# A 32-pass delta-rule scan on one core: products in one row, a solve beside the inversion, diagonal blocks packed by DMA

## The chip, the cores and the metric

The kernel runs on one core of a Trainium2 chip. The metric is the device time of one execution in microseconds, lower is better. A core has TensorE (PE) for matrix products, VectorE (DVE), ScalarE (ACT), GpSimd (POOL) and SyncE (SP), whose only work here is to issue transfers; the engines run their own instruction streams and wait for each other through semaphores.

## The reference

Two transformer layers with adaptive norms, each with an attention and a mixture of experts. Only the first layer's attention is touched: a gated delta rule over T = 256 tokens, for B = 8 sequences, H = 8 heads and M = 8 modes per head, keys and values 64 wide.

```
def step(S, inp):
    q_t, k_t, v_t, b_g, b_beta = inp
    S = S * jnp.exp(b_g)[..., None, None]
    kv = jnp.einsum('mbhk,mbhkv->mbhv', k_t, S)
    dv = (v_t[None] - kv) * b_beta[..., None]
    S = S + k_t[..., :, None] * dv[..., None, :]
    o_t = jnp.einsum('mbhk,mbhkv->mbhv', q_t, S)
    return (S, o_t)
_, ys = jax.lax.scan(step, S0, (qt, kt, vt, gt, bt))
o = jnp.einsum('tmbhv,hm->bthv', ys, mode_w)
```

## The kernel before

`program` runs the phases one after another. `phase_l0_pairs` holds the scan. It makes 32 passes, one for each pair of heads (HP = 4) and sequence (8). In a pass the 256 tokens are cut into NC = 4 chunks of C = 64, two heads side by side on 64 partitions each. The scan inside a chunk is turned into a triangular system: `products` (TensorE) makes the chunk's key-key and key-query products, `decayed` (VectorE) weights them into `pn`, and the 32x32 diagonal blocks of the systems (4 chunks x 8 modes for each quarter of the partitions) are collected in `diag`, a part of the buffer `tmp`, and inverted together on VectorE by `invert`: a transpose, then steps j = 1 to 30 of two small operations each, then a transpose back into `zt`. Then, chunk after chunk, `right_side`, `solve` with the upper block, `carry`, `solve` with the lower block and `state_step` run on TensorE, and between each two ScalarE copies the result out of PSUM (`chunk`: copies to `r`, `w`, `r`, `w`).

Two passes are interleaved in one body: `cur` is solved while `nxt` is prepared (its products, and its inversion at the end of the body), and `after` is projected. The order is the order in which each engine's `body` is written. TensorE does chunks 0 and 1 of `cur` first, which need the inversion that the body before ended with; then products of `nxt` in turns with chunk 2 of `cur`; then chunk 3 while VectorE inverts. Chunk 3's right side needs the state that `state_next(it, 2)` makes on VectorE, and `gated` on VectorE takes the finished output before TensorE's last product of the body. Before, `pack_diagonals` on ScalarE copies the diagonal blocks, 4 copies for chunks 0 and 1, and 4 for chunks 2 and 3; each waits for `decayed` of its chunks and for the second `rotate_sum` (`xr_done`), since `diag` lies in `tmp`. Of the phases ahead, two loads serve below: line 289 loads one block of weights, 64 KB to 128 partitions, with nothing in flight; line 294 loads the mode logits, each transfer 256 runs of 32 bytes. A transfer of prefixes (line 556) is 512 runs of 768 bytes. SyncE issues `load_decays` and `load_prefixes` for the pass after next. `drive` unrolls two bodies in a loop of three turns and two bodies behind it, for each of 4 pairs of heads, and one body ahead of all in which there is no `cur`.

## Time and profile before

| | |
|---|---|
| median of 3 runs | 3769.75 us (3768.24 to 3771.94) |
| the profiled execution | 3767.49 us, span 3765.6 us |
| TensorE busy | 2639.7 us, 70% |
| VectorE busy | 2517.2 us, 67% |
| ScalarE busy | 950.8 us, 25% |
| mean granted TensorE clock | 0.734 of full |

Busy shares are averages over all phases. No engine is busy throughout, so the time of the scan is read from the order in which the engines wait for each other inside one pass, on the timelines.

### The profile page before, as it was taken

Reading aid. Unit: us, or ns where it says so; the run is one execution under the profiler, and the core shown is the slowest. Engines: PE = TensorE matmul, PEld = TensorE weight load, DVE = VectorE, ACT = ScalarE, POOL = GpSimd, SP = SyncE. Lnnn points to the kernel's source line nnn. Section 1 sums busy time; section 2 is a strip of 40 time slices with the busy share of each in tenths; the row PEclk is TensorE's granted clock in tenths of the full one; section 3 lists DMA queues with packets and bytes.
Section 4 is the critical chain, followed back from the end, with each engine's and each line's share of the span. In section 5 each row is a group of like instructions: output and inputs, shape, how many; then the busy total and the mean of one; then the engine's idle time right before and its main releaser. Section 6 shows DMA issues by size and latency. Waiting matters only on the chain. (4 is left out here: it accounts for less than half of the span.)

```text
span 3765.6 us, 84621 instructions
## 1 busy us (share of the span) xinstructions
PE 2639.7 (70%) x36732; PEld 1970.7 (52%) x36732; DVE 2517.2 (67%) x3652; ACT 950.8 (25%) x1371; POOL 5.7 (0%) x29
## 2 busy tenths in 40 slices
PE   2167777777777777777777777777765799943188
PEld 1056556665665566656555666566554344432166
DVE  4767777776677777766777777677773555545944
ACT  1123322222232222222332222223221122211011
POOL 0000000000000000000000000000000000000000
PEclk6577767777776667777776777677766899966589
DMA  1401101120110012000100210101100355400055
GB/s 28 131 21 30 22 21 25 29 48 21 21 30 22 21 27 54 21 21 22 30 22 21 49 27 21 21 21 30 21 2 2 77 124 122 108 10 0 0 195 176
DMA packets 68653, 159.49 MB, mean 42 GB/s; under 512 B 8032, under 2 KB 48624, under 8 KB 56192
## 3 DMA queue, kind: packets, MB, share of 16 engines
q1 hardware_dynamic: 68304, 154.19, 16.4%
q8 instruction: 298, 4.88, 0.5%
q14 instruction: 51, 0.42, 0.0%
HBM read 145.06 MB, written 9.11 MB: 41 GB/s over the span
## 5 line engine op out<-in xcount | busy, mean ns | idle before, releaser
L683 PE MATMUL pW<-pair_r,pair_zt 32*32 32x64 f32 x8192 | 384.0, 261 | 484.5 <-DVE pair_zt L992 292.9
L683 PEld LDWEIGHTS pW<-pair_r,pair_zt 32*32 32x32 f32 x8192 | 338.7, 136 | 562.0 <-issue 556.9
L932 DVE TENSOR_TENSOR pair_pn<-pS,pair_dd 128x512 f32<-128x512 f32 x256 | 176.8, 691 | 538.5 <-PE pS L626 538.5
L848 ACT ACTIVATE pair_tmp<-pair_pn 32x512 f32<-32x512 f32 x256 | 279.4, 1092 | 470.2 <-DVE pair_xr L925 372.1
L626 PE MATMUL pS<-pair_xr 64*64 64x128 f32 x4096 | 367.0, 342 | 20.1 <-DVE pair_xr L925 18.7
L983 DVE TENSOR_TENSOR pair_tmp<-pair_blk 128x30 f32<-128x30 f32 (+14 forms) x960 | 317.0, 330 | 34.3
L989 DVE TENSOR_TENSOR pair_blk<-pair_blk,pair_tmp 128x30 f32<-128x30 f32 (+14 forms) x960 | 318.3, 332 | 32.0
L626 PEld LDWEIGHTS pS<-pair_xr 64*64 64x64 f32 x4096 | 315.2, 177 | 34.7 <-issue 31.8
L698 PEld LDWEIGHTS pR<-pair_w,pair_pn 32*32 32x32 f32 x4096 | 169.5, 136 | 168.0 <-issue 168.0
L720 PE MATMUL pO<-pair_pn,pair_w 64*64 64x64 f32 x4096 | 198.8, 267 | 25.3 <-ACT pair_w L836 24.9
L720 PEld LDWEIGHTS pO<-pair_pn,pair_w 64*64 64x64 f32 x4096 | 190.7, 181 | 30.7 <-issue 30.7
L698 PE MATMUL pR<-pair_w,pair_pn 32*32 32x64 f32 x4096 | 191.4, 261 | 14.7
L832 ACT ACTIVATE pair_w<-pW 128x512 f32<-128x512 f32 x128 | 76.4, 597 | 484.1 <-PE pW L683 484.1
L708 PE MATMUL pW<-pair_w,pair_kn 64*64 64x64 f32 x3072 | 162.3, 283 | 50.6 <-ACT pair_w L836 50.6
L655 PE MATMUL pR<-pair_iw,pair_vt 64*64 64x512 f32 x512 | 175.7, 766 | 26.7 <-issue 26.7
L690 PE MATMUL pR<-pair_r,identf 32*32 32x512 f32 x512 | 188.8, 824 | 0.0
L1296 DVE TENSOR_TENSOR e_c<-e_c,e_s 128x512 f32<-128x512 f32 x128 | 88.5, 692 | 149.2 <-ACT e_s L1272 149.2
L708 PEld LDWEIGHTS pW<-pair_w,pair_kn 64*64 64x64 f32 x3072 | 150.6, 192 | 63.1 <-issue 63.1
L834 ACT ACTIVATE pair_r<-pR 128x512 f32<-128x512 f32 x128 | 76.4, 597 | 330.6 <-PE pR L698 330.6
L836 ACT ACTIVATE pair_w<-pW 128x512 f32<-128x512 f32 x128 | 76.4, 597 | 293.8 <-PE pW L683 293.8
L925 DVE TENSOR_TENSOR pair_xr<-pair_xr,pair_tmp 128x2048 f32<-128x2048 f32 x64 | 146.3, 2286 | 1.1
L919 DVE TENSOR_TENSOR pair_tmp<-pair_xn,pair_sin 128x2048 f32<-128x2048 f32 x64 | 146.2, 2284 | 0.0
(354 smaller groups left out, 3926.7 us busy)
## 6 DMA issues: line engine op xcount, KB each, us to landing
pair_arow<-rows_a SPq DMA_DIRECT2D x64, 512.0 KB, 6.2
e_c<-comb SPq DMA_DIRECT2D x64, 512.0 KB, 6.1
pair_grow<-rows_g SPq DMA_DIRECT2D x64, 384.0 KB, 5.4
e_gr<-gates SPq DMA_DIRECT2D x16, 1024.0 KB, 6.3
e_w<-in_fc SPq DMA_DIRECT2D x32, 256.0 KB, 2.8
e_sr<-slotrows SPq DMA_DIRECT2D x16, 512.0 KB, 8.3
e_w<-in_moe SPq DMA_DIRECT2D x33, 192.0 KB, 2.3
pair_cos<-tab_cos SPq DMA_DIRECT2D x16, 256.0 KB, 9.5
```

The costliest lines, as they stand in the source:

```text
L626: last = mm(ps[hs, i, m, :, :], x[:, 1, :], x, start=True, stop=True)
L655: last = mm(pr[hs, :, :].rearrange("p m v -> p (m v)"), vt[p][hs, C * c:C * c + C], iw[hp % 2][hs, :, :].rearrange("p m v -> p (m v)"), st ...
L683: last = mm(pw[rs, m, :], zt[p][rs, c * M + m, :], r[rs, m, :], start=True, stop=True)
L690: last = mm(pr[rs, :, :].rearrange("p m v -> p (m v)"), k.identf[rs, rs], r[rs, :, :].rearrange("p m v -> p (m v)"), start=True, stop=False)
L698: last = mm(pr[Q[g][1], m, :], pn[p][Q[g][0], 1, m, C * c + CB:C * c + C], w[Q[g][0], m, :], start=False, stop=(m == M - 1))
L708: last = mm(pw[hs, m, :], kn[p][hs, c, m, :], w[hs, m, :], start=True, stop=True)
L720: last = mm(po[hs, 0, C * c:C * c + C], w[hs, m, :], pn[p][hs, 0, m, C * c:C * c + C], start=(c == 0 and m == 0), stop=(m == M - 1))
L848: last = cp(by_block[rs, cs, :, :], src[:, cs, :, CB * q:CB * q + CB], ACT.Copy)
L925: v.tensor_tensor(xr[p][:, :, :, ts], xr[p][:, :, :, ts], tmp[:, :, :, :], ALU.add)\
L932: v.tensor_tensor(pn[p][:, :, ms, C * c:C * c + C].rearrange("p a m t -> p m a t"), ps[:, i, :, :, :], bc(dd[:, ms, c, :], 2, 2), ALU.mult ...
L983: v.tensor_tensor(o, blk[:, j + 1:CB, j:j + 1].broadcast_to([P, later, j]), blk[:, j:j + 1, 0:j].broadcast_to([P, later, j]), ALU.mult)\
L989: v.tensor_tensor(blk[:, j + 1:CB, 0:j], blk[:, j + 1:CB, 0:j], o, ALU.add)\
```

## The change

It reorders the middle of a body on TensorE and VectorE, moves `state_next(it, 2)` and `gated` inside the inversion, and replaces the 8 ScalarE copies of a pass by 16 transfers from `pn` to `diag` on SyncE's queue. `diag` now holds a block's elements contiguously, and the first transpose of the inversion reads it through a strided view. `half` counts the passes of one parity, for the two semaphores `packed0` and `packed1`.

```diff
+        diag = spare[:, 0:CB * CB].rearrange("p (n t) -> p n t", t=CB)
         outer = spare[:, CB * CB:2 * CB * CB]
 
...
-                def body(it, p, cur, nxt, after):
+                def pack_diagonals(n, p, pair):
+
+                    sp.wait_ge(S("pn_done"), n * 8 + 4 * pair + 4)
+                    sp.wait_ge(S("xr_done"), n * 2 + 2)
+                    stand(sp)
+                    for g in range(2):
+                        for q in range(2):
+                            for c in (2 * pair, 2 * pair + 1):
+                                sp.dma_start(diag[Q[g][q], c * M:c * M + M, :],
+                                             pn[p][Q[g][q], 1, :, C * c + CB * q:C * c + CB * q + CB])\
+                                    .then_inc(S(f"packed{p}"), 16)
...
                         load_decays(*after)
+                    if nxt is not None:
+                        pack_diagonals(nx, 1 - p, 0)
+                        pack_diagonals(nx, 1 - p, 1)
...
                     if nxt:
                         products(nx, np_, 0, 0)
                         products(nx, np_, 0, 1)
-                    if cur:
-                        out_pairs(it, p, 1)
-                    if nxt:
                         products(nx, np_, 1, 0)
                         products(nx, np_, 1, 1)
                         turn_keys(nx, np_, 0)
                     if cur:
+                        out_pairs(it, p, 1)
+                    if nxt:
+                        products(nx, np_, 2, 0)
+                        turn_keys(nx, np_, 1)
+                        products(nx, np_, 2, 1)
+                        products(nx, np_, 3, 0)
+                        turn_keys(nx, np_, 2)
+                        products(nx, np_, 3, 1)
+                    if cur:
                         right_side(it, p, hp, 2)
                         out_state(it, p, 2)
                     if nxt:
-                        turn_keys(nx, np_, 1)
+                        gate_value(nx, np_, nxt[1])
                     if cur:
                         solve(it, p, 2, 0)
-                    if nxt:
-                        products(nx, np_, 2, 0)
-                    if cur:
                         carry(it, p, 2)
-                    if nxt:
-                        products(nx, np_, 2, 1)
-                        turn_keys(nx, np_, 2)
-                    if cur:
                         solve(it, p, 2, 1)
-                    if nxt:
-                        products(nx, np_, 3, 0)
-                    if cur:
                         state_step(it, p, 2)
-                    if nxt:
-                        products(nx, np_, 3, 1)
-                    if cur:
                         out_pairs(it, p, 2)
-                    if nxt:
-                        gate_value(nx, np_, nxt[1])
                     if after:
                         project(it + 2, p, after[1], isinstance(after[0], int))
                     if cur:
...
-
-                    act.wait_ge(S("pn_done"), n * 8 + 4 * pair + 4)
...
-                        for q in range(2):
-                            rs = Q[g][q]
-                            src = pn[p][rs, 1, :, :].rearrange("p m (c t) -> p c m t", c=NC)
-                            last = cp(by_block[rs, cs, :, :], src[:, cs, :, CB * q:CB * q + CB], ACT.Copy)
-                    last.then_inc(S("packed"), 1)
...
                         chunk(it, 1)
+                    if cur:
+                        right_early(it, 2)
                     if nxt:
-                        pack_diagonals(it + 1, 1 - p, 0)
+                        gate_value(it + 1, 1 - p)
                     if cur:
-                        chunk(it, 2)
-                    if nxt:
-                        pack_diagonals(it + 1, 1 - p, 1)
-                        gate_value(it + 1, 1 - p)
+                        chunk_rest(it, 2)
...
-                def invert(n, p, between):
-
-                    dve.wait_ge(S("packed"), n * 2 + 2)
-                    v.transpose(blk[:, :, :], diag).then_inc(S("turned"), 1)
+                def invert(n, p, done, early, late):
+
+                    dve.wait_ge(S(f"packed{p}"), 256 * done)
+                    v.transpose(blk[:, :, :], diag.rearrange("p n t -> p t n")).then_inc(S("turned"), 1)
                     dve.wait_ge(S("turned"), n + 1)
                     v.memset(blk[:, :, :].rearrange("p t s -> p (t s)")[:, 0:CB * CB:CB + 1], 1.0)
...
+                        if early and j == 10:
+                            early()
+                        if late and j == 27:
+                            late()
                         v.tensor_tensor(blk[:, j + 1:CB, 0:j], blk[:, j + 1:CB, 0:j], o, ALU.add)\
                             .then_inc(S("cleared"), 1)
                         dve.wait_ge(S("cleared"), n * (CB - 2) + j)
                     v.transpose(zt[p][:, :, :].rearrange("p n t -> p t n"), blk[:, :, :]).then_inc(S("inverted"), 1)
...
                         fade(it, p, 1)
                         state_next(it, 1)
                     if nxt:
-                        decayed(nx, np_, 0)
-                        decayed(nx, np_, 1)
+                        decayed(nx, np_, 0, 0)
                         rotate_sum(nx, np_, 1)
+                        decayed(nx, np_, 0, 1)
+                        decayed(nx, np_, 1, 0)
+                        decayed(nx, np_, 1, 1)
                         keys(nx, np_, 0)
+                        decayed(nx, np_, 2, 0)
                         keys(nx, np_, 1)
-                        decayed(nx, np_, 2)
+                        decayed(nx, np_, 2, 1)
+                        decayed(nx, np_, 3, 0)
                         keys(nx, np_, 2)
-                        decayed(nx, np_, 3)
+                        decayed(nx, np_, 3, 1)
                     if cur:
                         fade(it, p, 2)
-                        state_next(it, 2)
                     if nxt:
                         scale_by_prefix(nx, np_)
-                        finish = (lambda: gated(it)) if cur else (lambda: None)
-                        invert(nx, np_, finish)
+                        invert(nx, np_, half + 1, (lambda: state_next(it, 2)) if cur else None, (lambda: gated(it)) if cur else None)
                     elif cur:
+                        state_next(it, 2)
                         gated(it)
                     if cur:
                         add_out(it, cur[0])
```

TensorE's stream from the first `turn_keys` of the body on, before (pS are the products, pK the turned keys, pR and pW the right sides and solves, pO the outputs; a number with x counts matrix products):

```order
L638 MATMUL pK<-identf,pair_xr 64x64 x16
L652 ISA
L655 MATMUL pR<-pair_iw,pair_vt 64x512 x2
L660 MATMUL pR<-pair_st,pair_xr 64x64 x16
L668 MATMUL pO<-pair_xr,pair_st 64x64 x16
L632 ISA
L638 MATMUL pK<-identf,pair_xr 64x64 x16
L683 MATMUL pW<-pair_r,pair_zt 32x64 x16
L619 REGISTER_ALU
L621 REGISTER_ALU
L626 MATMUL pS<-pair_xr 64x128 x8
L690 MATMUL pR<-pair_r,identf 32x512 x2
```

and after:

```order
L653 MATMUL pK<-identf,pair_xr 64x64 x16
L735 MATMUL pO<-pair_pn,pair_w 64x64 x16
L634 REGISTER_ALU
L636 REGISTER_ALU
L641 MATMUL pS<-pair_xr 64x128 x8
L647 ISA
L653 MATMUL pK<-identf,pair_xr 64x64 x16
L636 REGISTER_ALU
L641 MATMUL pS<-pair_xr 64x128 x8
L636 REGISTER_ALU
L641 MATMUL pS<-pair_xr 64x128 x8
L647 REGISTER_ALU
```

The products of chunks 2 and 3 stood between the steps of `cur`'s chunk 2 (the pR and pW rows); now they stand in one row with the turned keys, and chunk 2 begins behind them.

SyncE's stream in one body, before (`pair_arow` are the decays, `pair_grow` the prefixes):

```order
L551 ISA
L551 DMA pair_arow<-rows_a 64x2048
L551 ISA
L551 DMA pair_arow<-rows_a 64x2048
L556 ISA
L556 DMA pair_grow<-rows_g 64x8x192
L556 ISA
L556 DMA pair_grow<-rows_g 64x8x192
```

and after:

```order
L551 ISA
L551 DMA pair_arow<-rows_a 64x2048
L551 ISA
L551 DMA pair_arow<-rows_a 64x2048
L562 ISA
L563 ISA
L568 DMA pair_tmp<-pair_pn 32x8x32 x8
L562 REGISTER_ALU
L568 DMA pair_tmp<-pair_pn 32x8x32 x8
```

The transfers into `pair_tmp`, the packing, stand between the two loads that were there, 8 for chunks 0 and 1 and 8 for chunks 2 and 3.

VectorE's stream after the change, at step j = 10 of the inversion, and at step j = 27:

```order
L980 TENSOR_TENSOR pair_tmp<-pair_blk 128x210
L983 REGISTER_ALU
L948 TENSOR_TENSOR pair_st<-pair_faded,pW 128x512
L988 TENSOR_TENSOR pair_blk<-pair_blk,pair_tmp 128x21x10
```

```order
L980 TENSOR_TENSOR pair_tmp<-pair_blk 128x108
L983 REGISTER_ALU
L960 TENSOR_TENSOR pair_og<-pO,pair_gt 128x256
L988 TENSOR_TENSOR pair_blk<-pair_blk,pair_tmp 128x4x27
```

`state_next` (into `pair_st`) stood ahead of the inversion and now stands in step 10; `gated` (into `pair_og`) stood in step 16 and now stands in step 27.

## Rows read from the trace of the kernel before

**Rows 1.** The page, costliest groups: line, engine, form, xcount | busy us, mean ns | idle before.
```profile
L925 DVE TENSOR_TENSOR pair_xr<-pair_xr,pair_tmp 128x2048 f32<-128x2048 f32 x64 | 146.3, 2286 | 1.1
```

**Rows 2.** Timeline of VectorE, one pass: start us, length us, line, form, [idle before <-releaser].
```profile
1121.68 1.24 DVE L977 STREAM_TRANSPOSE pair_blk<-pair_tmp 128x1024 f32<-128x1024 f32 x1
...
1129.19 0.38 DVE L989 TENSOR_TENSOR pair_blk<-pair_blk,pair_tmp 128x210 f32<-128x210 f32 x1
...
1134.39 0.43 DVE L963 TENSOR_TENSOR pair_og<-pO,pair_gt 128x256 f32<-128x256 f32 x1
...
1143.41 0.27 DVE L989 TENSOR_TENSOR pair_blk<-pair_blk,pair_tmp 128x108 f32<-128x108 f32 x1
...
1145.23 1.91 DVE L992 STREAM_TRANSPOSE pair_zt<-pair_blk 128x1024 f32<-128x1024 f32 x1
...
1170.55 0.69 DVE L951 TENSOR_TENSOR pair_st<-pair_faded,pW 128x512 f32<-128x512 f32 x1 [1.00 <-PE pW L708]
1172.18 0.69 DVE L932 TENSOR_TENSOR pair_pn<-pS,pair_dd 128x512 f32<-128x512 f32 x1 [0.95 <-PE pS L626]
...
1200.16 0.69 DVE L932 TENSOR_TENSOR pair_pn<-pS,pair_dd 128x512 f32<-128x512 f32 x1 [1.11 <-PE pS L626]
...
1202.18 3.35 DVE L957 TENSOR_TENSOR pair_xr<-pair_xr,pair_grow 128x3072 f32<-128x3072 f32 x1
1205.45 1.24 DVE L977 STREAM_TRANSPOSE pair_blk<-pair_tmp 128x1024 f32<-128x1024 f32 x1
```

**Rows 3.** Timeline of TensorE, the same pass.
```profile
1119.90 1.07 PE L655 MATMUL pR<-pair_iw,pair_vt 64*64 64x512 f32 x4
...
1128.93 1.97 PE L720 MATMUL pO<-pair_pn,pair_w 64*64 64x64 f32 x32 [0.78 <-ACT pair_w L836]
...
1174.30 1.93 PE L626 MATMUL pS<-pair_xr 64*64 64x128 f32 x32
1176.05 1.11 PE L638 MATMUL pK<-identf,pair_xr 64*64 64x64 f32 x32
1176.98 1.04 PE L655 MATMUL pR<-pair_iw,pair_vt 64*64 64x512 f32 x4
...
1186.12 1.97 PE L626 MATMUL pS<-pair_xr 64*64 64x128 f32 x16
```

**Rows 4.** Timeline of ScalarE, the same pass.
```profile
1137.59 0.60 ACT L830 ACTIVATE pair_r<-pR 128x512 f32<-128x512 f32 x1 [2.02 <-PE pR L655]
...
1179.19 4.32 ACT L848 ACTIVATE pair_tmp<-pair_pn 32x512 f32<-32x512 f32 x4 [10.87 <-DVE pair_xr L925]
...
1200.88 4.50 ACT L848 ACTIVATE pair_tmp<-pair_pn 32x512 f32<-32x512 f32 x4 [2.95 <-DVE pair_pn L932]
```

**Rows 5.** One line's instructions: the transpose that begins the inversion (ns min/median/max, first and last start).
```profile
L977 DVE STREAM_TRANSPOSE pair_blk<-pair_tmp x32: 1234/1237/1246, 202.5 to 2794.1; 128x1024 f32<-128x1024 f32 x32
```

**Rows 6.** The DMA issues of line 294 on SyncE's queue: ns min/median/max.
```profile
L294 SPq DMA_DIRECT2D ml<-in_mode_logits x2: 616/632/647, 54.3 to 55.0; - x2
```

**Rows 7.** The same view of line 289's one transfer, to its landing.
```profile
DMA to landing us min/median/max: 1.7/1.7/1.7
```

**Rows 8.** Windows: us, busy time and count by engine, granted clock, DMA share, GB/s.
```profile
56.00:57.00 1.00, 0.00 (x0) 0.00 (x0) 0.00 (x0) 0.00 (x0) 0.00 (x0) 0.50 0.05 3
1041.00:1042.00 1.00, 0.89 (x13) 0.25 (x11) 0.88 (x4) 0.60 (x1) 0.00 (x0) 1.00 1.12 236
1176.00:1178.00 2.00, 2.00 (x47) 1.44 (x44) 1.82 (x3) 0.00 (x0) 0.00 (x0) 1.00 0.00 0
1186.00:1188.00 2.00, 2.00 (x20) 1.57 (x16) 0.00 (x0) 0.60 (x1) 0.00 (x0) 0.50 0.03 8
```

**Rows 9.** Timeline of all engines around a back edge of the loop.
```profile
1050.91 0.42 DVE L963 TENSOR_TENSOR pair_og<-pO,pair_gt 128x256 f32<-128x256 f32 x1
...
1055.81 1.97 PE L655 MATMUL pR<-pair_iw,pair_vt 64*64 64x512 f32 x4 [3.65 <-issue]
...
1057.81 0.60 ACT L830 ACTIVATE pair_r<-pR 128x512 f32<-128x512 f32 x1 [4.53 <-PE pR L655]
```

More of the change, by code:

```diff
@@ L558, in load_prefixes, with body @@
                             .then_inc(S("grow_in"), 16)
-                def body(it, p, cur, nxt, after):
+                def pack_diagonals(n, p, pair):
[8 more added lines that the diff above has]
+                                    .then_inc(S(f"packed{p}"), 16)
+                def body(it, half, p, cur, nxt, after):
                     nx = it + 1
@@ L723, in out_pairs, with body @@
                         last.then_inc(S("o_done"), 1)
-                def body(it, p, cur, nxt, after):
+                def body(it, half, p, cur, nxt, after):
                     nx, np_ = it + 1, 1 - p
@@ L836, in chunk, with body @@
                     cp(w[:, :, :], pw[:, :, :], ACT.Copy).then_inc(S("w_late"), 1)
[L838 to L851 removed]
+                def chunk(it, c):
+                    right_early(it, c)
+                    chunk_rest(it, c)
+                def body(it, half, p, cur, nxt, after):
                     if after:
@@ L992, in invert, with body @@
                     v.transpose(zt[p][:, :, :].rearrange("p n t -> p t n"), blk[:, :, :]).then_inc(S("inverted"), 1)
-                def body(it, p, cur, nxt, after):
+                def body(it, half, p, cur, nxt, after):
                     nx, np_ = it + 1, 1 - p
```

31 lines of the change are left out of this document (11 added, 20 removed).

## The prediction

> **What bounds the kernel now.** The scan is 32 equal passes: the transpose that begins an inversion starts first at 202.5 us and last at 2794.1 us [rows 5], (2794.1 - 202.5) / 31 = 83.6 us a pass, and I follow one pass, from 1121.68 to 1205.45 [rows 2]. I read VectorE's timeline first, since the inversion is the one long thing that nothing of the next body's solves can pass, then the timelines of TensorE and ScalarE for what it waits on.
>
> The pass has three stretches. The inversion takes from 1121.68 to 1147.14 (1145.23 + 1.91), VectorE busy throughout. Then chunks 0 and 1 are solved on TensorE while VectorE rotates, and VectorE's state sum starts at 1170.55 after waiting 1.00 us for TensorE, so TensorE sets this stretch. The third stretch, from the first product's weighting at 1172.18 to the next inversion at 1205.45, takes 33.3 us, and in it VectorE has little to do. The reader should see two things there. The last weighting (line 932) comes only at 1200.16, because the products of chunks 2 and 3 stand between the steps of a chain of solves, and the engine answers the small ones at the low clock: 16 products at 1186.12 take 1.97 us where 32 at 1174.30 take 1.93 [rows 3], with a granted clock of 0.50, the 1.2 GHz level, at 1186 and of 1.00, the 2.4 GHz level, at 1176 [rows 8]. And ScalarE packs for 4.32 us at 1179.19, ahead of its first copy for chunk 2, and for 4.50 us at 1200.88, the last thing before the inversion [rows 4].
>
> **The row of products, -16.0 us a pass.** Until the first weighting, 1172.18 to 1172.87, the pass is as it was. Then VectorE makes the rotation sum of 2.29 us [rows 1] and the second weighting, 0.69: done at 1175.85, and TensorE's products (1, 1) start at about 1175.9. Behind them stand, without a step of ScalarE between them, four more halves of products, three turns of keys and one `out_pairs`. At the full clock, 32 products are spaced (1176.05 - 1174.30) = 1.75 us, so 0.87 for a half of 16, and 32 of the 64x64 kind 0.93 (1176.98 - 1176.05) [rows 3]; `out_pairs` has the count and shape of a turn. 5 x 0.87 + 4 x 0.93 = 8.1 us: the row ends at 1184.0. VectorE answers each piece with 0.69 us, less than TensorE takes for one, and the buffers' halves alternate, so I take no wait between them. The last weighting ends 0.15 + 0.69 later, at 1184.8. Before it ended at 1200.85 [rows 2]: 16.0 us earlier. The engine was at the full clock in the same place before, busy from end to end [rows 8]; at the low clock the row would cost twice, 8 us more, the first bound.
>
> **The packing, +2.4 us.** Before, 1200.85 to 1205.45 is 4.6 us. The new packing of chunks 2 and 3 is eight transfers of 256 runs of 128 bytes. No row shows a transfer within SBUF, so I bound it. The issue: the nearest row by its number of runs is line 294, also 256 runs, at 0.63 us an issue [rows 6], some 0.65 with the gap. The landing of a transfer alone: 1.7 us [rows 7]. Eight: 0.2 for the semaphore + 7 x 0.65 + 1.7 = 6.5, and with waking VectorE and a little queueing I take 7.0. Below: issues every 0.5 us give 5.4. Above: the movement itself may set the pace. Two prefix transfers move 236 GB/s in runs of 768 bytes, 307 runs a microsecond or 3.3 ns each, whole queue [rows 8]; at that price a transfer of 256 runs takes 0.83, and eight 0.2 + 6.7 + 1.7 = 8.6. The eight of chunks 0 and 1 can start when products (1, 1) are weighted, 1175.9 + 0.87 + 0.15 + 0.69 = 1177.6, and have 7 us for themselves. The prefix scaling (3.35 us at 1202.18) and the fade fit inside the 7 us, and would come to light only if packing took under 4.6. On SyncE's queue the transfers stand behind the decays' load, which goes out earlier in the body, and ahead of the prefixes' load, whose own wait (the scaling) ends about when the last packing is issued; its data is wanted a pass later.
>
> The Trainium skill, "DMA: Bandwidth & Descriptors", section "Rules for kernel authors", speaks against this edit: coalesce small transfers, since under 64 KB one pays mostly overhead, and its "Anatomy of one DMA" puts the fixed part at about 2.0 us. Here each is 32 KB. By 2.0 in place of 1.7 for the last landing the sum would be 0.3 us a pass more; by 2.0 for each of sixteen in turn it would be the rival in series below, at 32 us. The trace agrees with a fixed part (1.7 us for 64 KB) [rows 7].
>
> **Smaller terms.** The first transpose now reads with a stride; the last one writes with one and takes 1.91 against 1.24 us [rows 2]: +0.7, between 0 and 0.7. The state sum of chunk 2 moves from the shadow of ScalarE's packing into the inversion: +0.7. Is its input there in time? Step 10 begins 7.5 us into an inversion (1129.19 - 1121.68) [rows 2]. If that starts at 1184.8 + 7.0 = 1191.8, the state sum is asked for at 1200.0. TensorE starts chunk 2 at 1184.0; right side, outputs and three steps take 9.0 us as in chunk 3 (1119.90 to 1128.93) [rows 3], with 1.0 for the gate projection and 1.1 for the state step it has the state at 1195.1: 5 us to spare. Chunk 3 then waits for the sum, to 1200.7, and takes 9.0 + 2.0: outputs done at 1211.7. `gated` at step 27 is reached 1143.41 - 1121.68 = 21.7 us in [rows 2], less the old `gated` and plus the two terms above 22.7, at 1214.5. 2.8 us to spare, which low-clock solves can eat: +0.5 on the mean.
>
> `gated` so late has a price at the other side. TensorE's last product and the next body's right side and ScalarE's copy of it follow: from `gated` to the end of that copy is 1138.19 - 1134.39 = 3.8 us [rows 2, 4]. From `gated` to the end of the inversion will be 1147.14 - 1143.41 + 0.43 = 4.2, so the next solve still waits for the inversion. But around the loop's back edge TensorE sits idle for 3.65 us, and it is 1058.41 - 1050.91 = 7.5 us [rows 9]: the solve starts 3.3 us late. Before this lay beside the inversion. I count 8 such pass changes: +27 us in all. ScalarE loses 8.8 us a pass and gains nothing by it that the path shows.
>
> **The sum.** -16.0 + 2.4 + 0.7 + 0.7 + 0.5 = -11.7 us a pass, in the 31 passes that have both halves: -363. With +27, and +3 for the first body, whose packing has only the longer transfers: -333. The profiled execution is 3767.5 us (span 3765.6), so 3434; the median of the runs is 2.3 above it, 3437, and I say 3440. One microsecond a pass is 31 us, about 0.8%; 0.2%, what a measurement can tell from nothing, is a quarter of a microsecond a pass. Bounds: packing of 5.4, no stride term, no low clock give 50 + 22 + 15 less, 3350; packing of 8.6 and 2.5 us of low clock over the pass give 50 + 78 more, 3568.
>
> **Rivals.**
> *The clock stays low.* The row and the solves behind it are done at 1.2 GHz in many passes. For it: the chunk 2 of before ran so, and TensorE will pause about 2 us before products (1, 1), for the rotation sum. Against: 1174 to 1178 ran full [rows 8]. All of the row at the low level is +8 us a pass, 3690; half of it 3565. I give it 14%, for 3570 to 3700.
> *The transfers go in turn (slower).* If the queue served one packing transfer after another, each with its own 1.7 us [rows 7], sixteen from 1177.6 end at 1204.8, 0.6 before the old start, and with the other terms (0.7 + 0.7 + 27/31) the pass is 1.7 us longer: 3825. It decides from 1.6 us a transfer, (1205.45 - 2.3 - 1177.6) / 16. Against it: the prefix pair moves 1024 runs in under 4 us at a DMA share of 1 [rows 8]. By the page's 2.0 each it would be some 4.8 us a pass more than that. 5%.
> *One engine does it.* Line 294's transfers went at a DMA share of 0.05, which is one of sixteen, and 3 GB/s in 32-byte runs, 10.7 ns a run [rows 8]: 2.7 us a transfer, 44 for sixteen, the inversion at 1221.4, 18 us a pass later, 4340. For it: the number of runs is the same. Against: those read the same few bytes for all partitions, these have 32 partitions on both sides. 3%.
> *Better than the bounds*, under 3365: 4%.
> The forecast has 74%, its own range 3365 to 3570. Leaving out the better case and the upper part of the clock's, the range is 3370 to 3600. Faster by over 0.2% takes forecast, clock and the better case: 92%. Slower 7%, no change 1%.
>
> **What would show it.** The stretch from one inversion to the next: 72 us where it was 83.6. In it, the last weighting 12.6 us after the first one where it was 28; then eight issues spaced 0.65 us and the transpose about 7 us behind the weighting, 1.9 us long if the stride costs; ScalarE without packing; no idle time of VectorE at steps 10 and 27; TensorE's first solve right behind the inversion but for the passes at back edges, where ScalarE's copy ends its wait. I am wrong if the products of the row are spaced 1.7 us and more, if the transfers land one after another, or if VectorE waits inside the inversion for chunk 2 or 3.

## The result and the profile after

The changed kernel takes 3428.73 us (median of 4 runs, 3426.33 to 3433.29) against 3769.03 us before (4 runs), a ratio of 0.910 with a 95% interval of 0.908 to 0.911. The prediction was 3440, its range 3370 to 3600. The profiled execution has a span of 3428.2 us and a mean granted clock of 0.769, where it was 0.734.

The page of the kernel after, busy time of each engine and the hardware queue of SyncE (packets, MB, share of the engines):

```profile
PE 2526.8 (74%) x36732; PEld 1890.7 (55%) x36732; DVE 2537.2 (74%) x3652; ACT 677.8 (20%) x1115; POOL 5.7 (0%) x29
q1 hardware_dynamic: 207568, 171.00, 21.3%
```

Two lines' instructions of the kernel after, the packing issues, with their time to landing, and the first transpose (ns min/median/max, first and last start):

```profile
L568 SPq DMA_DIRECT2D pair_tmp<-pair_pn x512: 585/612/1729, 190.4 to 2453.4; - x171
...
DMA to landing us min/median/max: 1.9/2.0/3.8
L974 DVE STREAM_TRANSPOSE pair_blk<-pair_tmp x32: 1915/1926/1948, 204.4 to 2455.4; 128x1024 f32<-128x1024 f32 x32
```

The last row answers to [rows 5]: (2455.4 - 204.4) / 31 = 72.6 us a pass for 83.6. The issue takes 0.612 us, near line 294's 0.632 [rows 6], and the landing 2.0 for the 1.7 of [rows 7]. The transpose takes 1.93 for 1.24.

Timeline of VectorE in the kernel after, one pass:

```profile
1078.19 1.94 DVE L974 STREAM_TRANSPOSE pair_blk<-pair_tmp 128x1024 f32<-128x1024 f32 x1 [2.72 <-DMA pair_tmp<-pair_pn]
...
1086.41 0.69 DVE L948 TENSOR_TENSOR pair_st<-pair_faded,pW 128x512 f32<-128x512 f32 x1
...
1100.91 0.42 DVE L960 TENSOR_TENSOR pair_og<-pO,pair_gt 128x256 f32<-128x256 f32 x1
...
1103.06 1.91 DVE L991 STREAM_TRANSPOSE pair_zt<-pair_blk 128x1024 f32<-128x1024 f32 x1
...
1132.14 0.69 DVE L948 TENSOR_TENSOR pair_st<-pair_faded,pW 128x512 f32<-128x512 f32 x1
1133.13 0.69 DVE L929 TENSOR_TENSOR pair_pn<-pS,pair_dd 128x512 f32<-128x512 f32 x1 [0.30 <-PE pS L641]
1133.74 2.28 DVE L923 TENSOR_TENSOR pair_xr<-pair_xr,pair_tmp 128x2048 f32<-128x2048 f32 x1
...
1145.12 0.69 DVE L929 TENSOR_TENSOR pair_pn<-pS,pair_dd 128x512 f32<-128x512 f32 x1 [0.18 <-PE pS L641]
...
1146.42 3.35 DVE L954 TENSOR_TENSOR pair_xr<-pair_xr,pair_grow 128x3072 f32<-128x3072 f32 x1
...
1153.28 1.92 DVE L974 STREAM_TRANSPOSE pair_blk<-pair_tmp 128x1024 f32<-128x1024 f32 x1 [3.50 <-DMA pair_tmp<-pair_pn]
```

Read it against [rows 2]. From the first weighting (1133.13) to the end of the last (1145.81) are 12.7 us, where they were 28.7. Then VectorE scales by the prefixes and waits 3.50 us for the packing: 7.5 us from the weighting to the inversion, for 4.6. Inside the inversion the state sum (1086.41) and `gated` (1100.91) show no wait.

Timeline of TensorE in the kernel after, the same pass:

```profile
1101.48 1.19 PE L797 MATMUL pO<-pair_wo,pair_og 128*128 128x128 f32 x4 [1.84 <-DVE pair_og L960]
...
1105.36 1.97 PE L670 MATMUL pR<-pair_iw,pair_vt 64*64 64x512 f32 x4 [2.69 <-issue]
...
1108.11 1.59 PE L698 MATMUL pW<-pair_r,pair_zt 32*32 32x64 f32 x26 [0.78 <-ACT pair_r L836]
...
1131.47 3.59 PE L641 MATMUL pS<-pair_xr 64*64 64x128 f32 x48
...
1136.77 1.09 PE L641 MATMUL pS<-pair_xr 64*64 64x128 f32 x16 [1.71 <-DVE pair_pn L929]
1137.66 1.13 PE L653 MATMUL pK<-identf,pair_xr 64*64 64x64 f32 x32
1138.59 1.13 PE L735 MATMUL pO<-pair_pn,pair_w 64*64 64x64 f32 x32
1139.53 1.07 PE L641 MATMUL pS<-pair_xr 64*64 64x128 f32 x16
...
1144.01 1.07 PE L641 MATMUL pS<-pair_xr 64*64 64x128 f32 x16
```

From 1136.77 on the pieces stand 0.9 us apart with nothing between them; those at 1.97 us in [rows 3] are at 1.07 now. At 1101.48 to 1108 the pass change at a back edge is seen: TensorE sits idle 2.69 us after its last product, and the first solve starts 3.1 us after the inversion's end (1103.06 + 1.91).

Timeline of SyncE's queue in the kernel after, the packing of chunks 2 and 3:

```profile
1145.90 5.97 SPq L568 DMA_DIRECT2D pair_tmp<-pair_pn  x8
...
1152.11 1.52 SPq L556 DMA_DIRECT2D pair_grow<-rows_g  x2
```

Windows of the kernel after (columns as in [rows 8]): the stretch from the inversion's end to the first weighting, the row of products, and one microsecond of the packing:

```profile
1104.97:1133.13 28.16, 23.64 (x388) 17.78 (x390) 22.80 (x16) 5.38 (x9) 0.00 (x0) 0.63 0.17 40
1133.13:1145.81 12.68, 10.97 (x247) 10.02 (x245) 9.62 (x13) 0.00 (x0) 0.00 (x0) 1.00 0.14 21
1150.00:1151.00 1.00, 0.88 (x16) 0.36 (x14) 0.00 (x0) 0.52 (x1) 0.00 (x0) 1.00 0.28 49
```

The same stretches, as means over the 31 passes that have both halves (us; "row" runs from the first weighting's start to the last one's end; "wait inside" is VectorE's, at the state sum and at `gated` together):

| | period | inversion's end to first weighting | row | row's end to inversion | inversion | wait inside |
|---|---|---|---|---|---|---|
| before | 83.60 | 25.24 | 28.26 | 4.64 | 25.48 | 0.03 |
| after | 72.61 | 25.65 | 12.79 | 7.28 | 26.93 | 0.19 |

31 x (83.60 - 72.61) = 341 us, and the medians of the runs differ by 340: the scan's passes hold all of it.

### The profile page after: what moved, and what is told of

Its sections match the earlier page's. It is cut to its first block and busy times, and to the rows that moved or that the text cites. A ratio compares the mean times of both kernels' runs of the same rounds, so it can differ in the third digit from the quotient of the medians.

```text
span 3428.2 us, 84925 instructions
## 1 busy us (share of the span) xinstructions
PE 2526.8 (74%) x36732; PEld 1890.7 (55%) x36732; DVE 2537.2 (74%) x3652; ACT 677.8 (20%) x1115; POOL 5.7 (0%) x29
## 5 line engine op out<-in xcount | busy, mean ns | idle before, releaser
L698 PE MATMUL pW<-pair_r,pair_zt 32*32 32x64 f32 x8192 | 350.6, 246 | 160.3 <-ACT pair_r L842 99.7
L698 PEld LDWEIGHTS pW<-pair_r,pair_zt 32*32 32x32 f32 x8192 | 305.7, 125 | 241.5 <-issue 236.8
L641 PE MATMUL pS<-pair_xr 64*64 64x128 f32 x4096 | 307.2, 304 | 63.0 <-DVE pair_pn L929 44.3
L641 PEld LDWEIGHTS pS<-pair_xr 64*64 64x64 f32 x4096 | 275.1, 156 | 72.8 <-issue 72.8
L713 PEld LDWEIGHTS pR<-pair_w,pair_pn 32*32 32x32 f32 x4096 | 141.3, 117 | 138.8 <-issue 138.8
L713 PE MATMUL pR<-pair_w,pair_pn 32*32 32x64 f32 x4096 | 160.8, 234 | 18.2 <-issue 3.2
L705 PE MATMUL pR<-pair_r,identf 32*32 32x512 f32 x512 | 155.8, 689 | 0.0
L675 PEld LDWEIGHTS pR<-pair_st,pair_xr 64*64 64x64 f32 x3072 | 116.9, 141 | 64.4 <-issue 64.4
L914 DVE TENSOR_TENSOR pair_xr<-pair_xn,pair_cos 128x2048 f32<-128x2048 f32 x64 | 145.6, 2276 | 0.0
L908 DVE TENSOR_TENSOR_SCAN pair_dd<-pair_arow,pair_dd 128x2048 f32<-128x2048 f32 x32 | 141.6, 4425 | 3.6
```

The source lines that it names most:

```text
L641: last = mm(ps[hs, i, m, :, :], x[:, 1, :], x, start=True, stop=True)
L698: last = mm(pw[rs, m, :], zt[p][rs, c * M + m, :], r[rs, m, :], start=True, stop=True)
L705: last = mm(pr[rs, :, :].rearrange("p m v -> p (m v)"), k.identf[rs, rs], r[rs, :, :].rearrange("p m v -> p (m v)"), start=True, stop=False)
L713: last = mm(pr[Q[g][1], m, :], pn[p][Q[g][0], 1, m, C * c + CB:C * c + C], w[Q[g][0], m, :], start=False, stop=(m == M - 1))
```

## The experiments

Each is an edit of the kernel after unless it says "of before". Ratios are to the kernel before with a 95% interval, and the stretches are those of the table above.

**The new order with ScalarE's packing.** The 8 copies go to ScalarE again, behind chunk 1's copies and ahead of chunk 2's first one, and `diag` gets before's layout again:

```diff
-                    if nxt is not None:
-                        pack_diagonals(nx, 1 - p, 0)
-                        pack_diagonals(nx, 1 - p, 1)
...
                         chunk(it, 1)
+                    if nxt:
+                        pack_diagonals(it + 1, 1 - p, 0)
+                        pack_diagonals(it + 1, 1 - p, 1)
```

> The new order on all engines, but the diagonal blocks packed by ScalarE again (all 8 copies ahead of its first copy for chunk 2), with the contiguous first transpose. Theory A: the order makes the gain, and the transfers are only a price. Then from the last weighting to the inversion is 4.6 us, where the changed kernel has 7.2, and the first transpose 1.24 us for 1.93. ScalarE's first copy for chunk 2 comes 2.4 us later, which eats half the slack ahead of step 10 of the inversion. Some 2.7 us a pass less than the changed kernel (3429): about 3345, ratio to before 0.888. Rival B: the transfers are what makes the gain, because packing on ScalarE holds up chunk 2's solves and these the inversion: then VectorE waits in step 10 for 3 us and more, and the time is 3429 or above.

Measured: 3402.21 us, 0.901 (0.900 to 0.903), better than the kernel after but far from the expected 3345. Row 12.68, packing 4.51, inversion 29.0. Timeline of VectorE and ScalarE in this kernel:

```profile
1075.81 0.69 DVE L949 TENSOR_TENSOR pair_st<-pair_faded,pW 128x512 f32<-128x512 f32 x1 [4.00 <-PE pW L708]
...
1134.62 4.47 ACT L845 ACTIVATE pair_tmp<-pair_pn 32x512 f32<-32x512 f32 x4 [2.74 <-DVE pair_pn L930]
...
1139.11 0.60 ACT L821 ACTIVATE pair_r<-pR 128x512 f32<-128x512 f32 x1
1139.12 1.25 DVE L975 STREAM_TRANSPOSE pair_blk<-pair_tmp 128x1024 f32<-128x1024 f32 x1 [0.57 <-ACT pair_tmp L845]
```

The last copy of the packing ends at 1139.09, and only then ScalarE takes chunk 2's right side. Chunk 2 comes late for step 10, where VectorE waits 4.00 us here and 2.91 on the mean (0.10 in the kernel after). So the two prices meet, and the rival's wait came without its time: the packing by ScalarE is 2.8 us shorter and the transpose 0.7, but 2.8 come back as a wait. The new order alone is worth 367 us; with it in place, the transfers cost 27 us more than they give.

**The old order with the packing by transfers (of before).** Line for line the transfers, the strided transpose and ScalarE's freed time, in before's order:

```diff
                         load_decays(*after)
+                    if nxt is not None:
+                        pack_diagonals(nx, 1 - p, 0)
+                        pack_diagonals(nx, 1 - p, 1)
...
                         chunk(it, 1)
-                    if nxt:
-                        pack_diagonals(it + 1, 1 - p, 0)
...
                     if nxt:
-                        pack_diagonals(it + 1, 1 - p, 1)
                         gate_value(it + 1, 1 - p)
...
-                    v.transpose(blk[:, :, :], diag).then_inc(S("turned"), 1)
+                    v.transpose(blk[:, :, :], diag.rearrange("p n t -> p t n")).then_inc(S("turned"), 1)
```

> The kernel before, with only the packing changed: 16 transfers in place of ScalarE's 8 copies, the order of all else as it was. Theory A (the order is the gain, the transfers by themselves are not): ScalarE's first copy for chunk 2 is no longer held up by 4.32 us of packing, so that chunk's solves and the products between them start 3.2 us earlier; from the last weighting to the inversion it is 7.3 us for 4.6, and the first transpose takes 0.7 longer. -3.2 + 2.7 + 0.7: no gain, 3770, between 3740 and 3800. Rival B (freeing ScalarE gives a good part of the 340 us): 3650 or less.

Measured: 3612.38 us, 0.958 (0.957 to 0.960). The account by which ScalarE's packing is free in the old order, 3740 to 3800, falls. The packing is 7.30 us and the inversion 26.16, as that account had it, but the row is 19.49 where it was 28.26. Windows, the kernel before and then this one:

```profile
1172.18:1200.85 28.67, 25.31 (x472) 21.95 (x468) 9.72 (x13) 6.67 (x8) 0.00 (x0) 0.75 0.01 2
```

```profile
1201.17:1219.52 18.35, 17.39 (x424) 15.33 (x424) 9.61 (x14) 2.39 (x4) 0.00 (x0) 1.00 0.12 18
```

And the place at which they part, first on TensorE in the kernel before, then on ScalarE and TensorE in this one (another pass):

```profile
1184.28 1.92 PE L683 MATMUL pW<-pair_r,pair_zt 32*32 32x64 f32 x32 [3.22 <-ACT pair_r L830]
```

```profile
1049.18 0.60 ACT L845 ACTIVATE pair_r<-pR 128x512 f32<-128x512 f32 x1 [12.19 <-PE pR L675]
1050.10 1.15 PE L653 MATMUL pK<-identf,pair_xr 64*64 64x64 f32 x32
1051.17 1.08 PE L698 MATMUL pW<-pair_r,pair_zt 32*32 32x64 f32 x32
1052.19 1.09 PE L641 MATMUL pS<-pair_xr 64*64 64x128 f32 x16
```

Before, ScalarE's copy for chunk 2 stood behind its 4.32 us of packing [rows 4], TensorE waited 3.22 us for it, and afterwards the granted clock is low: 32 products of the solve take 1.92 us, against 1.08 here. With the packing gone from that place there is neither the wait nor the low clock (0.75 in the one window, 1.00 in the other). Two experiments take that apart.

**ScalarE's packing moved behind its copies for chunk 2 (of before).** No transfer and no new order of products:

```diff
                         chunk(it, 1)
-                    if nxt:
-                        pack_diagonals(it + 1, 1 - p, 0)
                     if cur:
                         chunk(it, 2)
                     if nxt:
+                        pack_diagonals(it + 1, 1 - p, 0)
                         pack_diagonals(it + 1, 1 - p, 1)
```

> The kernel before, with no transfer and no new order on TensorE and VectorE: ScalarE alone does its 8 packing copies behind its four copies for chunk 2 instead of 4 ahead of them. Theory A (what the transfers gave in the old order, 157 us, came from no longer holding up TensorE at chunk 2, so any place that does not hold it up gives as much): from the first to the last weighting 19.5 us for 28.3, as with the transfers; ScalarE starts packing when its last copy for chunk 2 is done, some 2 us ahead of the last weighting, and needs 8.8 us: about 7 us to the inversion for 4.6. 83.6 - 8.8 + 2.4 = 77.2 us a pass, about 3570. Rival B (the transfers helped by something else, ScalarE's load or the buffer): at or above 3740.

Measured: 3540.81 us, 0.939 (0.937 to 0.940). This moves one line and is worth 228 us. Timeline of ScalarE and window of the row in this kernel:

```profile
1186.19 0.60 ACT L836 ACTIVATE pair_w<-pW 128x512 f32<-128x512 f32 x1 [2.38 <-PE pW L683]
1186.68 8.90 ACT L848 ACTIVATE pair_tmp<-pair_pn 32x512 f32<-32x512 f32 x8
```

```profile
1170.44:1189.71 19.27, 19.14 (x463) 17.02 (x460) 9.71 (x14) 5.29 (x7) 0.00 (x0) 0.97 0.01 3
```

The row is 19.52 us, the same as with transfers, at a clock of 0.97; the packing, now 8.90 us in one piece, begins inside the row and puts off the inversion by 1.3 us (5.91 for 4.64).

**The wait filled with products (of before).** TensorE's wait stays, but in it chunk 2's first products are made three times more, which puts the same values into PSUM again:

```diff
+                def filler(n, p):
+                    pe.wait_ge(S("pn_done"), n * 8 + 3)
+                    stand(pe)
+                    for again in range(3):
+                        for m in range(4):
+                            for hs in G:
+                                x = xr[p][hs, m, :, 2 * C:3 * C]
+                                mm(ps[hs, 0, m, :, :], x[:, 1, :], x, start=True, stop=True)
...
+                        if nxt:
+                            filler(nx, np_)
                         solve(it, p, 2, 0)
```

> The kernel before, in which TensorE repeats chunk 2's first products three times (48 matrix products, 2.6 us at the full clock, results overwritten by the same values) inside the 3.2 us in which it waits for ScalarE behind the packing. Nothing is released earlier: the wait is filled, not removed. Theory A (of the 8.8 us that the row lost with the transfers, 3.2 is the wait and 5.6 the low clock that follows it, because the engine was idle): the granted clock stays at 2.4 GHz through the stretch, 4 to 5.6 us a pass less, 3595 to 3645. Rival B (the solves' own short pauses bring the clock down whatever the wait is): within 20 us of 3769, or slower by what the filler sticks out.

Measured: 3612.13 us, 0.958 (0.956 to 0.960). The row is 23.15 us. Timeline of TensorE and window of the row in this kernel:

```profile
1204.73 2.82 PE L637 MATMUL pS<-pair_xr 64*64 64x128 f32 x48
...
1208.20 1.08 PE L693 MATMUL pW<-pair_r,pair_zt 32*32 32x64 f32 x32 [0.65 <-ACT pair_r L842]
1209.22 1.09 PE L626 MATMUL pS<-pair_xr 64*64 64x128 f32 x16
```

```profile
1196.96:1219.01 22.05, 21.27 (x508) 18.99 (x504) 9.60 (x14) 6.73 (x8) 0.00 (x0) 0.99 0.01 2
```

The solve still waits for the same copy (0.65 us are left), and behind it everything runs at full clock. Work that nobody uses makes the kernel 157 us faster. So of the 8.7 us that the row loses when the packing leaves that place (28.26 to 19.52), 5.1 are the clock that fell in the pause (28.26 to 23.15), and the other 3.6 go with the pause, which was 3.22 us long in the pass shown.

**The state sum ahead of the inversion.**

```diff
                         fade(it, p, 2)
+                        state_next(it, 2)
                     if nxt:
                         scale_by_prefix(nx, np_)
-                        invert(nx, np_, half + 1, (lambda: state_next(it, 2)) if cur else None, (lambda: gated(it)) if cur else None)
+                        invert(nx, np_, half + 1, None, (lambda: gated(it)) if cur else None)
```

> The changed kernel with chunk 2's state sum ahead of the inversion again, as before the change. Theory A (the solve beside the inversion is a part of the gain by itself): VectorE waits for chunk 2's state step, some 10.3 to 11 us behind the last weighting at the full clock, up to 14 where the clock is low, and only then inverts: 3.5 to 5 us a pass more than the changed kernel, 3540 to 3580, ratio 0.94 to 0.95. Rival B (chunk 2 is done before the packing has landed, and the place of the sum is worth nothing): 3429.

Measured: 3648.16 us, 0.968 (0.966 to 0.970), worse than either account. Timeline of VectorE in this kernel:

```profile
1147.47 0.68 DVE L942 TENSOR_TENSOR pair_faded<-pair_st,pair_gam 128x512 f32<-128x512 f32 x1
1158.21 0.69 DVE L948 TENSOR_TENSOR pair_st<-pair_faded,pW 128x512 f32<-128x512 f32 x1 [10.06 <-PE pW L723]
...
1162.18 1.95 DVE L974 STREAM_TRANSPOSE pair_blk<-pair_tmp 128x1024 f32<-128x1024 f32 x1
```

VectorE waits 10.06 us for chunk 2, which now comes behind the whole row, and the inversion starts 14.65 us behind the row instead of 7.28. The time is above what was expected in the main because the edit puts the sum ahead of the prefix scaling too, so that its 3.35 us stand behind the wait and no longer beside it. The place of this one small sum is worth 7.1 us a pass, 219 us: without it the new order would lose most of what it gives.

**Packing the last two chunks one by one.** The four transfers of chunk 2 wait for its own weighting only, those of chunk 3 for the last.

```diff
-                    sp.wait_ge(S("pn_done"), n * 8 + 4 * pair + 4)
+                    sp.wait_ge(S("pn_done"), n * 8 + (4 * pair + 4 if lone is None else 2 * lone + 2))
...
-                        pack_diagonals(nx, 1 - p, 1)
+                        pack_diagonals(nx, 1 - p, 1, 2)
+                        pack_diagonals(nx, 1 - p, 1, 3)
```

> The changed kernel, with the 8 transfers of chunks 2 and 3 parted: chunk 2's four go out once its own weighting is done, some 2.7 us ahead of chunk 3's four. Theory A (the issues set the pace, 0.61 us long and some 0.68 apart): sixteen issues in a row from the time that chunk 1 is weighted, 7.2 us ahead of the last weighting, end 3.7 us behind it, and the last lands 2.0 us after its issue: 5.3 us from the last weighting to the inversion instead of 7.2, 1.9 us a pass less, about 3370, ratio 0.894. Rival B (each weighting is followed by a fixed lag of queue and landing, whatever the number of issues): stays near 7 us, about 3425.

Measured: 3404.48 us, 0.903 (0.902 to 0.905). The stretch fell from 7.28 to 6.49, where 5.3 was expected. The sixteen issues do go out in one row, as the expectation had it, but not all at the usual 0.61 us: 59 of this kernel's 512 issues take over 1 us, up to 1.92 (48 in the kernel after, up to 1.73), and each holds all that stand behind it. What the issues take over 0.65 us adds up to 1.3 us a pass, and the last one ends 5.1 us behind the last weighting on the mean, for the expected 3.7.

**The last eight issues on two queues.** ScalarE's queue, idle at that time, issues four of them:

```diff
-                    for g in range(2):
+                    for g in range(2 if pair == 0 else 1):
...
+                def pack_half(n, p):
+                    act.wait_ge(S("pn_done"), n * 8 + 8)
+                    act.wait_ge(S("xr_done"), n * 2 + 2)
+                    stand(act)
+                    for q in range(2):
+                        for c in (2, 3):
+                            act.dma_start(diag[Q[1][q], c * M:c * M + M, :],
+                                          pn[p][Q[1][q], 1, :, C * c + CB * q:C * c + CB * q + CB])\
+                                .then_inc(S(f"packed{p}"), 16)
...
                        chunk(it, 1)
+                    if nxt:
+                        pack_half(it + 1, 1 - p)
```

> The changed kernel, with four of the last eight transfers issued by ScalarE on its own queue beside SyncE's four. Theory A (issues set the pace): 0.2 + 3 x 0.68 + 2.0 + 0.2, so 4.5 to 5 us from the last weighting to the inversion instead of 7.2: 2.4 us a pass less, about 3353, ratio 0.890. Rival B (the 2048 runs themselves, their making or moving, set the pace): unchanged at 7.2, 3429. ScalarE is idle there; its first copy for chunk 2 may come up to 0.5 us later, which nothing waits for.

Measured: 3345.88 us, 0.887 (0.885 to 0.888): 83 us under the kernel after. The stretch is 4.74 us. Timeline of the engines in this kernel:

```profile
1114.49 0.69 DVE L942 TENSOR_TENSOR pair_pn<-pS,pair_dd 128x512 f32<-128x512 f32 x1 [0.18 <-PE pS L641]
...
1115.33 2.84 ACTq L857 DMA_DIRECT2D pair_tmp<-pair_pn  x4
...
1119.58 1.93 DVE L987 STREAM_TRANSPOSE pair_blk<-pair_tmp 128x1024 f32<-128x1024 f32 x1 [0.44 <-DMA pair_tmp<-pair_pn]
```

Only 0.44 us of waiting is left in this pass; fade and prefix scaling, which took cover under the packing, now take most of the stretch. That the same eight transfers are in place 2.5 us earlier from two queues, each still with 2.0 to 2.1 us from issue to landing (medians of the two queues), shows that issuing them was the limit and not moving the bytes. The Trainium skill, "DMA: Bandwidth & Descriptors", section "Issuing engines are not separate DMA queues", says that several issuing engines save only the time to initiate a transfer, "usually small relative to the DMA itself". The first half agrees; here that time is eight times 0.61 us behind one another with 2.0 to land, and it was the larger part.

**`gated` at step 24 instead of 27.**

```diff
-                        if late and j == 27:
+                        if late and j == 24:
```

> The changed kernel with the gated output taken in step 24 of the inversion instead of step 27. Theory A (so late a place makes the next body's right side late, by 3.3 us at the 8 or 9 back edges of the loop and by 0.3 elsewhere, and the output is there 3.2 us ahead of step 27): the place is 1.85 us earlier, no wait of VectorE but in a few passes; 9 x 1.85 + 22 x 0.3 = 23 us less than the changed kernel: 3406, ratio 0.904. Rival B (the pauses at back edges move along, or VectorE waits for the output): 3429 or more.

Measured: 3427.93 us, 0.909 (0.908 to 0.910), no change. From the inversion's end to the next first solve, the mean went from 1.13 to 0.36 us as expected. The kind of pass tells where it went. In the 8 passes at back edges the stretch from the inversion's end to the first weighting fell from 28.37 to 26.63 us, 14 us in all. In the other 23 it rose from 24.71 to 24.91, the inversion is 0.15 us longer, since the output is not always there at step 24 (wait 0.26 for 0.09), and 0.08 more went ahead of it: some 12 us back. The 23 passes differ by the clock: in the kernel after, seven of them have a mean granted clock above 0.7 in this stretch and take 23.0 to 23.8 us, here one does. Why these passes and not others is not shown.

**The rotation sum ahead of the first weighting.**

```diff
                         rotate_parts(nx, np_, 1)
+                        rotate_sum(nx, np_, 1)
...
                         decayed(nx, np_, 0, 0)
-                        rotate_sum(nx, np_, 1)
                         decayed(nx, np_, 0, 1)
```

> The changed kernel with VectorE's second rotation sum ahead of the fading and the sum of the state of chunk 1, where VectorE waits 1.3 us for TensorE in 2 of 3 passes. Theory A: TensorE's pause of some 2 us ahead of products (1, 1) waits for the rotation sum alone; filled, the row is 1.3 us shorter in those passes and unchanged where VectorE comes late: 25 to 40 us less than the changed kernel, 3389 to 3404, ratio 0.901. Rival B: the state sum, now later, holds up the first weighting by as much: 3429.

Measured: 3417.15 us, 0.906 (0.905 to 0.908), 12 us less than after, where 25 to 40 were expected. The row is 11.61 for 12.79, but the first weighting comes 0.69 later (26.34 for 25.65): part of the 2.28 us was covered and part was not.

**Both: two queues and the rotation sum first.** The edits of the two experiments together.

> The two that should add: half of the last packing on ScalarE's queue, and the rotation sum first. From the kernel with two queues (3346) again 25 to 40 us less: 3306 to 3321, ratio 0.879. If TensorE's chunk 2 and 3, which in the kernel with two queues already end about when VectorE asks for them, set the end of the inversion instead, the gain is the same, since the row ends earlier for both. A rival: the low clock takes it back, 3340.

Measured: 3336.48 us, 0.886 (0.884 to 0.887), 92 us under the kernel after and the lowest median found, but with an interval that overlaps that of two queues alone (0.885 to 0.888): 9 us, where 25 to 40 were expected. The row is 1.6 us shorter than there (11.12 for 12.73), but the first weighting comes 0.8 later (26.42 for 25.61), and the inversion is 0.3 longer, with 0.52 us of waits for 0.23.

**Spare products in the pauses of chunks 0 and 1.** On the two-queue kernel, since the stretch ahead of the row runs at a clock of 0.68 (0.66 after). `fill` adds 16 products of 64x64, whose results nobody reads, ahead of the waits for ScalarE in `carry`, in the second `solve` and in `state_step`, three in a chunk:

```diff
+                def fill(it, p, c):
+                    if c in (0, 1):
+                        pe.wait_ge(S("pn_done"), it * 8 + (8 if c < 2 else 16))
+                        stand(pe)
+                        for m in range(8):
+                            for hs in G:
+                                x = xr[p][hs, m, 1, 0:C]
+                                mm(ps[hs, 0, m % 4, m // 4, :], x, x, start=True, stop=True)
```

> The kernel with two queues for the last packing (3346), and in chunks 0 and 1 sixteen spare matrix products (64x64, results unused) in each of the three waits of 0.78 us that TensorE has for ScalarE's copies; nothing else is moved. Theory A (the low clock of the first stretch, granted 0.68 there, comes from these pauses and is what makes TensorE the one that sets it): the steps go from 2.7 to 1.9 us, TensorE is done before VectorE, and the stretch from the inversion's end to the first weighting falls from 25.6 to VectorE's own 23.1: 2.5 us a pass, about 3270, ratio 0.867. Rival B (the spare products stick out of the waits, the clock stays low): 3346 to 3400.

Measured: 3418.26 us, 0.906 (0.904 to 0.908), 72 us slower than without it. Timeline of TensorE and one window in this kernel:

```profile
1112.40 1.97 PE L710 MATMUL pS<-pair_xr 64*64 64x64 f32 x32
1114.30 1.92 PE L725 MATMUL pR<-pair_w,pair_pn 32*32 32x64 f32 x32
...
1128.68 1.15 PE L710 MATMUL pS<-pair_xr 64*64 64x64 f32 x32
```

```profile
1107.00:1121.00 14.00, 12.81 (x188) 9.96 (x190) 8.97 (x7) 2.75 (x6) 0.00 (x0) 0.57 0.01 4
```

A fill takes 1.97 us at the low clock and 1.15 at the full one, for pauses of 0.78 us: too long a piece, so that it delays the step that it should only bridge. The clock itself did answer on the mean: 0.80 in the stretch from the inversion's end to the first weighting, for 0.68 without the fills. In 4 of the 31 passes it is full throughout, and there the stretch takes 23.0 us, the 23.1 that the expectation named as VectorE's own; 4 passes of the two-queue kernel reach as much without a fill, at clocks of 0.78 to 0.80. In the other 27 a part runs at the low level, as in the window shown (0.57 in a pass at a back edge), the fills cost 1.97 us there, and the stretch takes 27.7. The mean is 27.10 for 25.61, and the row 13.40 for 12.73. What filled one pause of 3.22 us well in the row did not carry over to short ones with pieces of this length.

**The same in all four chunks.**

```diff
-                    if c in (0, 1):
+                    if c in (0, 1, 2, 3):
```

> The same with the spare products in the waits of chunks 2 and 3 as well. Theory A: these chunks are done earlier behind the row, so VectorE's waits inside the inversion (0.1 to 0.3 us on the mean) go, and little more: 3255 to 3275. Rival B (the row's high clock already carries through chunk 2, and the spare products only delay chunks 2 and 3 by 0.1 us a wait, the output among them): 3270 to 3300.

The wait at the head of `fill` has a second case for the last pass, left out above. Measured: 3421.84 us, 0.906 (0.903 to 0.909), the same miss; the inversion is 28.2 us, 1.26 of it a wait at the state sum, since chunk 2's fill makes it late. A shorter fill was not tried.

## Why the prediction was right, and what in it was wrong

| term, us a pass | predicted | measured | where |
|---|---|---|---|
| row | -16.0 | -15.5 | 28.26 to 12.79 |
| row's end to inversion | +2.4 | +2.6 | 4.64 to 7.28 |
| stride, state sum and waits, in the inversion | +1.9 | +1.5 | 25.48 to 26.93 |
| end of inversion to first weighting | +0.9 (27 / 31) | +0.4 | 25.24 to 25.65; back edges +0.7, other passes -0.3 |

The sum is -11.0 a pass where -11.7 + 0.9 = -10.8 was predicted. The terms miss by +0.5, +0.2, -0.4 and -0.5 us a pass, each worth 6 to 16 us of the run, and cancel: that 3429 lies so near 3440 is luck in that part. No rival came: the row's clock is 0.95 on the mean of the passes, the transfers overlap (eight in 7.3 us with 2.0 us for each to land), and 49 GB/s were moved while packing, not 3.

- *The row* came as worked out: the pieces 0.9 us apart, and products (1, 1), which wait for the second weighting, start 3.64 us behind the start of the first one for a predicted 3.7.
- *The packing* of 7.28 for 7.0: the issue had the price of line 294's, and the landing was 0.3 above that of line 289. The 2.0 us that the prediction cites from the Trainium skill's "Anatomy of one DMA" are stated there for transfers that GpSimd issues; SyncE's here landed in the same 2.0 (median). With it the prediction's own sum is 7.3 us, as measured, and since the transfers overlap it was paid once and not sixteen times. The two-queue kernel shows that the issue was indeed what counts, so the upper bound, at the price of the runs, was not at work.
- *The place of the state sum* was right: its slack was predicted at 5 us and is 4.7 (median; 3.5 in the worst pass). `gated` had 3.2 for the predicted 2.8, and 0.1 in the worst pass. The stride and the moved sum are 0.69 and 0.69 as predicted, and the waits, for which I took 0.5, 0.19.
- *The back edges* had nearly the predicted price. In the 8 passes that follow one, the stretch to the first weighting is 28.37 us for 25.65 before: 22 us in all for a predicted 27 (2.69 us of issue time in the pass shown, and the solve 3.1 us late). The mean of the row in the table shows 13 us (31 x 0.41), because the other 23 passes went the other way, 24.71 us for 25.10, 9 us in all; seven of them, at a clock above 0.7, take 23.0 to 23.8. The prediction had no term for that.

What failed is a sentence beside the sum, which no term of it uses: "ScalarE loses 8.8 us a pass and gains nothing by it that the path shows". In the old order the path did show it. The packing of 4.32 us ahead of chunk 2's copy made TensorE wait 3.22 us, and the clock that fell there slowed the rest of the row: 8.7 of before's 28.3 us. I had seen the packing and the low clock, [rows 3], [rows 4] and [rows 8], and put the row's length down to the products standing between the solves. By that account the transfers in the old order would have gained nothing; they gained 157 us, and moving ScalarE's packing behind its copies for chunk 2 gained 228. The total came out right all the same because the new row was added up piece by piece, and the new order takes chunk 2 out of it, and the wait and the low clock with it. The gains overlap: 367 for the order alone, 157 for the transfers alone, 340 for both. The interleaving itself, at full clock and with no such wait, is worth 19.5 - 12.7 = 6.8 us of the row, not 15.5.

The kernel after is so not the best of its parts: with the new order, ScalarE's packing is 27 us faster than the transfers from one queue, and the transfers become worth their while only from two.

Open: why about one issue in ten takes over 1 us; why the clock is full ahead of the row in some passes and low in others of the same kernel; and whether shorter fills would bring more passes to the 23.0 us that some reach.

## What to carry to other kernels

When a chain of solves looks slow, take its longest single wait first and ask what stands ahead of its releaser on that engine: here one call moved behind four copies gave 228 us, two thirds of what the whole change gives. Cost a removed piece of work by what waits for the engine behind it, in the order that the kernel has now, and do not add up gains that remove the same wait. For many small transfers between which nothing waits, count the issues on the path and divide them over the queues of idle engines before anything else. And split a mean over passes by their kind before reading it: here +0.4 us was +2.7 at back edges and -0.4 elsewhere.

## What the runs showed of the hardware

- Filling a pause of 3.2 us with unused products kept the granted clock at 0.99 for 22 us, where it was 0.75 with the pause, and made the kernel 4.2% faster. Filling pauses of 0.78 us with pieces of 1.97 us (1.15 at the full clock) raised the mean clock of that stretch from 0.68 to 0.80 and made it 1.5 us longer all the same.
- An issue of a transfer of 256 runs took 0.61 us, and 48 of 512 took 1.1 to 1.7 us. Half of eight such transfers issued by ScalarE's queue brought the last landing 2.5 us forward.
- At a back edge of the loop TensorE sat idle 2.69 us for which the trace shows no releaser, and the 8 passes behind one took 2.7 us longer to the first weighting once the last dependent step stood late in the body.
- Inside SBUF a run of 128 bytes took 13 ns at the median of 131072, at a DMA share of 0.28 in the window shown: bytes and runs were far from the limit.
- A 32x32 transpose of 128x1024 took 1.93 us when it read with a stride and 1.25 when it did not, the price that a strided write has in [rows 2].
